# A turn of the loop fewer, with 32 tokens' keys and values made beside it, head norms summed by VectorE alone, and a new order of operations

**Trace summary.** The page is one execution under the profiler, slowest core; times in us unless marked ns, Lnnn a source line. Parts: engine busy times, 40 slices in busy tenths (PEclk is TensorE's granted clock), DMA queues, the critical chain, the costliest instruction groups (busy, mean ns, idle before and its releaser), DMA issues.

```text
span 479.4 us, 12101 instructions; the slowest of 8 cores (474.8 to 479.4 us)
## 1 busy us (share of the span) xinstructions
PE 422.2 (88%) x4599; PEld 336.6 (70%) x4599; DVE 360.9 (75%) x799; ACT 332.7 (69%) x598; POOL 332.8 (69%) x254
## 2 busy tenths in 40 slices
PE   2877779799999998998799989999899999999684
PEld 2644567578778786786687867778677777787663
DVE  4796893878878868888667887887978878878332
ACT  2670134579778778887688977878778778777542
POOL 7599176596696786967959678696696786756200
PEclk9957576999999999999989999999999999999887
DMA  6863531145364461562617625266154443241300
GB/s 168 226 222 115 163 97 37 45 89 125 98 133 99 117 185 60 119 138 85 133 45 223 146 78 133 76 192 175 47 133 116 152 90 93 42 133 57 77 1 16
DMA packets 24775, 53.66 MB, mean 112 GB/s; under 512 B 2800, under 2 KB 7024, under 8 KB 24720
## 3 DMA queue, kind: packets, MB, share of 16 engines
q1 hardware_dynamic: 24720, 52.91, 42.0%
HBM read 42.08 MB, written 10.81 MB: 110 GB/s over the span
## 4 chain that ended last, share of the span: by engine, by line
PE 53%; POOL 19%; issue 12%; DVE 8%; ACT 5%; DMA 2%; SPq 1%; POOLq 0%; DVEq 0%
PE ps L837 11%; PE ps L850 11%; POOL u L378 7%; PE ps L899 6%; PE ps L961 6%; PE ps L941 6%; POOL u L393 5%; PE ps L1000 4%; PE ps L1009 2%; POOL sq L386 2%; ACT pr L599 2%; DMA tr<-in_x 2%; POOL tabl L367 2%; POOL frs L398 1%; POOL fdiag L403 1%
## 5 line engine op out<-in xcount | busy, mean ns | idle before, releaser
L1310 DVE TENSOR_TENSOR tr<-ps,tabl 128x1024 f32<-128x1024 f32 x80 | 96.2, 1222 | 42.2 <-ACT sq L567 42.1
L393 POOL TENSOR_TENSOR u<-u,rn 128x1024 f32<-128x1024 f32 x40 | 75.3, 1904 | 73.7 <-DVE rn L1090 73.7
L378 POOL TENSOR_TENSOR u<-tr 128x512 f32<-128x512 f32 x80 | 100.8, 1276 | 12.8 <-DVE tr L1310 12.8
L567 ACT ACTIVATE sq<-ps 128x512 f32<-128x512 f32 x80 | 47.8, 599 | 50.5 <-PE ps L837 48.4
L837 PE MATMUL ps<-whi,xs 128*128 128x512 f32 x240 | 78.1, 408 | 0.0
L837 PE MATMUL ps<-wlo,xs 128*128 128x512 f32 x120 | 57.7, 481 | 4.5 <-issue 2.9
L837 PEld LDWEIGHTS ps<-whi,xs 128*128 128x128 f32 x240 | 47.5, 198 | 9.6 <-issue 2.9
L595 ACT ACT_TABLE_LOAD x40 | 51.3, 1283 | 0.7
L386 POOL TENSOR_TENSOR sq<-sq 128x1024 f32<-128x1024 f32 x20 | 47.5, 2373 | 5.0 <-ACT sq L567 5.0
L591 ACT ACTIVATE kT<-ps 64x512 f32<-64x512 f32 x80 | 47.2, 589 | 2.2 <-PE ps L850 0.8
L961 PE MATMUL ps<-od,wo 128*128 128x128 f32 x320 | 44.4, 282 | 0.7 <-ACT od L609 0.7
(11 more groups left out here) (188 smaller groups left out, 846.0 us busy)
## 6 DMA issues: line engine op xcount, KB each, us to landing
vf<-v_scratch SPq DMA_DIRECT2D x80, 256.0 KB, 5.1
v_scratch<-vs SPq DMA_DIRECT2D x20, 512.0 KB, 2.6
wraw<-in_wqkv SPq DMA_DIRECT2D x18, 512.0 KB, 8.0
wo<-in_wo SPq DMA_DIRECT2D x6, 512.0 KB, 7.2
w<-in_w SPq DMA_DIRECT2D x6, 341.0 KB, 7.6
w<-in_w SPq DMA_DIRECT2D x6, 192.0 KB, 8.6
od<-in_w SPq DMA_DIRECT2D x3, 341.0 KB, 4.0
tr<-in_x SPq DMA_DIRECT2D x3, 256.0 KB, 8.0
```

The lines of the kernel that those rows point to most:

```text
L378: pool.tensor_tensor(uh[:, j, :, :, lo], th[:, j, :, 0, :, lo], th[:, j, :, 1, :, hi], ALU.add).then_inc(added, 1)
L393: pool.tensor_tensor(x, x, rn[:, g % 2, j * H:(j + 1) * H].unsqueeze(2).broadcast_to([P, H, DH]), ALU.mult).then_inc((q_normed, k_normed)[ ...
L567: act.activation(sq[:, c * 512:c * 512 + 512], ps[:, QK_BANK[c], :], ACT.Square).then_inc(squared, 1)
L1310: v.tensor_tensor(tr[:, c, :, :].rearrange("p s (h d) -> p s h d", d=DH), q, cs, ALU.mult).then_inc(rotated, 1)
```

**Old kernel.**

| what | before |
|---|---|
| time, median of 3 (lowest to highest) | 480.18 us (478.65 to 481.09) |
| the profiled execution | 481.02 us |
| its span, slowest core (all cores) | 479.4 us (474.8 to 479.4) |
| TensorE busy | 422.2 us, 88% |
| VectorE busy | 360.9 us, 75% |
| ScalarE busy | 332.7 us, 69% |
| GpSimd busy | 332.8 us, 69% |
| `ffn_normalise`, once in each turn: first and last start | 106.4 and 469.5 us, 20 of them |

**Computes.**

```python
def attn_layer(x, Wqkv, qs, ksc, Wo):          # DIM 128, 16 heads of 64, WINDOW 32
    q, k, v = split(x @ Wqkv)                  # 3 x 1024 columns
    q, k = l2norm(q) * qs, l2norm(k) * ksc     # per head, over 64 columns
    q = q * cos * scale + rotate_half(q) * sin * scale
    k = k * cos / scale + rotate_half(k) * sin / scale
    # each window of 32 queries sees its own 32 keys and the 32 before, masked to a reach of 32
    out = local_attention(q, k, v)
    return out @ Wo
for i in range(6):
    x = attn_layer(shift_tokens(x), Wqkv[i], q_scale[i], k_scale[i], Wo[i]) + x
    x = ffn_layer(shift_tokens(x), ln_g[i], ln_b[i], W1[i], b1[i], W2[i], b2[i]) + x
```

**Patch.** Layer 1 loses its first tile, so that there are 19 turns, and a core hands out 247 tokens in place of 249 (the first core 319 in place of 305). The second tile of layer 1 still needs keys and values of the 32 tokens ahead of it. These are made by operations of their own beside the turns g = 1 to 4 (`light_*`), from the unsplit weights, and put where `carry_k` and the scratch had them. The tables are scaled by tile, only for the tiles in use. `fold_squares` is gone: VectorE sums the 64 squares of each head, in two operations of 16 heads. The order of operations in the loop is a new one on all four engines.

```diff
-THREE = 4
-OWN = (NT - 1) * P - (THREE - 1) * REACH - W - 1
+THREE = 5
+OWN = (NT - 1) * P - (THREE - 1) * REACH - 1
...
+TABLE_PIECES = [[(0, 2), (2, NT)], [(1, 3), (3, NT)]] + [[(t, t + 1) for t in range(1, NT)] for _ in range(2, LAYERS)]
+AFTER = INDEX[(1, 1)]
+LW = 2 * W
...
 (sync)
+                if g == AFTER:
+                    sp.wait_ge(l_v_evac, 1)
+                    for a in range(2):
+                        sp.dma_start(v_scr[P:P + W, a * HP * DH:(a + 1) * HP * DH], qm[LW + W * a:LW + W * a + W, 0:512]).then_inc(l_v_stored, 16)
+                    sp.wait_ge(l_v_stored, 32)
...
 (gpsimd)
-            def fold_squares(g):
-                sh = sq[:, :].rearrange("p (h s d) -> p h s d", s=2, d=DH // 2)
-                pool.wait_ge(squared, 4 * g + 4)
-                pool.tensor_tensor(sh[:, :, 0, :], sh[:, :, 0, :], sh[:, :, 1, :], ALU.add).then_inc(folded, 1)
+            def light_add():
+                pool.wait_ge(l_rotated, 1)
+                lu, lt = light_u.rearrange("p (h d) -> p h d", d=DH), light_tr[0:LW, :, :].rearrange("p s (h d) -> p s h d", d=DH)
+                for x in range(2):
+                    lo, hi = slice(32 * x, 32 * x + 32), slice(32 - 32 * x, 64 - 32 * x)
+                    pool.tensor_tensor(lu[:, :, lo], lt[:, 0, :, lo], lt[:, 1, :, hi], ALU.add).then_inc(l_added, 1)
+            def light_unit():
+                ...
+                pool.tensor_tensor(light_rn, light_ss, exponent[0:LW, :].broadcast_to([LW, 8]), ALU.pow).then_inc(l_inv, 1)
+                ...
+                pool.tensor_tensor(lu, lu, light_rn.unsqueeze(2).broadcast_to([LW, 8, DH]), ALU.mult).then_inc(l_normed, 1)
...
             for g in range(-4, G + 1):
+                if live(g):
+                    unit(g, 1)
+                if live(g + 3):
+                    table_half(g + 3)
+                if live(g + 1):
+                    add_halves(g + 1, 0, 0)
                 if live(g + 4):
-                    table_half(g + 4)
+                    weights(g + 4)
                 if live(g + 1):
                     add_halves(g + 1, 0, 1)
                 if live(g - 1):
                     ffn_inv_deviation(g - 1)
                     ffn_diagonal(g - 1)
                 if live(g + 1):
-                    fold_squares(g + 1)
                     add_halves(g + 1, 1, 0)
                     add_halves(g + 1, 1, 1)
                     unit(g + 1, 0)
-                    unit(g + 1, 1)
-                if live(g + 4):
-                    weights(g + 4)
-                if live(g + 2):
-                    add_halves(g + 2, 0, 0)
...
 (scalar)
+            def light_out():
+                act.wait_ge(l_projected, 1)
+                act.activation(light_v, ps[LW:P, O_BANK[0], :], ACT.Copy).then_inc(l_v_evac, 1)
+                act.wait_ge(tabs_ready, 4)
+                act.wait_ge(l_rotated, 1)
+                act.activation(light_sq, ps[0:LW, O_BANK[0], :], ACT.Square).then_inc(l_squared, 1)
+            def light_keys():
+                ...
             def carry_k(g):
+                if g == AFTER:
+                    return
...
 (tensor)
+            def light_project():
+                pe.wait_ge(f_x, 2)
+                for j in range(1, PARTS):
+                    pe.wait_ge(in_wqkv[j], 32)
+                pe.wait_ge(rotated, 4 * AFTER - 1)
+                for c in range(4):
+                    mm = pe.matmul(ps[W * c:W * c + W, O_BANK[0], :], xT[:, 1 + P - W:1 + P], wraw[:, INNER + 512 * c:INNER + 512 * c + 512], start=True, stop=True)
+                mm.then_inc(l_projected, 1)
+            def light_transposes():
+                pe.wait_ge(l_normed, 1)
+                pe.wait_ge(f_x, 2 * AFTER - 2)
+                for j in range(4):
+                    mm = pe.transpose(ps[:, A_BANK, LW * j:LW * j + LW], light_u[:, P * j:P * j + P], ident[0:LW, 0:LW])
+                mm.then_inc(l_trans, 1)
...
             def values(g, b):
+                if g == AFTER - 2 and b == 0:
+                    pe.wait_ge(l_squared, 1)
+                    pe.wait_ge(l_v_evac, 1)
...
 (vector)
+            def light_rotate():
+                ...
+                v.tensor_tensor(light_tr[0:LW, :, :].rearrange("p s (h d) -> p s h d", d=DH), k, cs, ALU.mult).then_inc(l_rotated, 1)
+            def light_sums():
+                v.wait_ge(l_squared, 1)
+                v.tensor_reduce(light_ss, light_sq.rearrange("p (h d) -> p h d", d=DH), AX, ALU.add).then_inc(l_summed, 1)
...
-            def square_sums(g):
-                v.wait_ge(folded, g + 1)
-                v.tensor_reduce(ss[:, :], sq[:, :].rearrange("p (h s d) -> p h s d", s=2, d=DH // 2)[:, :, 0, :], AX, ALU.add).then_inc(sq_summed, 1)
+            def square_sums(g, j):
+                v.wait_ge(squared, 4 * g + 2 * j + 2)
+                v.tensor_reduce(ss[:, j * H:(j + 1) * H], sq[:, j * INNER:(j + 1) * INNER].rearrange("p (h d) -> p h d", d=DH), AX, ALU.add).then_inc(sq_summed, 1)
...
 (the rest: the new order of the loops of ScalarE, TensorE and VectorE, of which VectorE's end of a turn is)
+                if live(g + 3):
+                    rotate(g + 3, 0)
+                    rotate(g + 3, 1)
+                    square_sums(g + 3, 0)
+                    rotate(g + 3, 2)
+                if live(g + 1):
+                    add_x(g + 1)
+                if live(g + 3):
+                    square_sums(g + 3, 1)
```

More of the change, by code:

```diff
@@ L178, in program @@
         pick4 = sb("pick4", [P, 4])
-        rowsum = sb("rowsum", [P, 32, 4])
+        light_tr = sb("light_tr", [P, 2, 512])
+        light_small = sb("light_small", [P, 2, 8])
+        rowsum = light_tr[:, 0, 0:P].rearrange("p (q c) -> p q c", c=4)
+        light_tab = silu_row
+        light_u = qm[0:LW, 0:512]
+        light_v = qm[LW:P, 0:512]
+        light_sq = scl[0:LW, 0:2, :].rearrange("p l c -> p (l c)")
+        light_ss, light_rn = (light_small[0:LW, j, :] for j in range(2))
         sign, size = (prod[:, 2 * D:4 * D], fg[:, 0:2, :].rearrange("p k n -> p (k n)"))
@@ L219, in program @@
             sem(n) for n in ("f_bsum", "f_bias", "f_gate", "f_a", "f_gelu", "f_ag", "f_y", "f_x"))
+        l_tab, l_tab_ready, l_projected, l_squared, l_v_evac, l_v_stored, l_rotated, l_summed, l_guarded, l_inv, l_added, l_normed, l_trans, l_k_evac = (
+            sem(n) for n in ("l_tab", "l_tab_ready", "l_projected", "l_squared", "l_v_evac", "l_v_stored", "l_rotated", "l_summed", "l_guarded",
+                             "l_inv", "l_added", "l_normed", "l_trans", "l_k_evac"))
         edge_link, back_trans, y_scaled, y_ready, out_done = (sem(n) for n in ("edge_link", "back_trans", "y_scaled", "y_ready", "out_done"))
@@ L238, in live, with table_count @@
             return 0 <= g < G
+        def table_count(L, t):
+            return sum(len(p) for p in TABLE_PIECES[:L]) + 1 + sum(t1 <= t for _, t1 in TABLE_PIECES[L])
         def needs(g):
@@ L295, in load_wqkv @@
                 sp.wait_ge(w_low, PARTS * (L - 1) + j + 1)
+                if L == 2 and j:
+                    sp.wait_ge(l_projected, 1)
                 sp.dma_start(part(wraw, j), part(wqkv_d[L * P:L * P + P, :], j)).then_inc(in_wqkv[j], 16)
@@ L316, in _ @@
             sp.wait_ge(mod_mm, 2)
+            for j in range(2):
+                sp.dma_start(light_tab[W * j:W * j + W, :], tab_d[P - W:P, 2 * DH:4 * DH]).then_inc(l_tab, 16)
             sp.wait_ge(kv_done, GROUPS)
@@ L378, in add_halves @@
                 pool.tensor_tensor(uh[:, j, :, :, lo], th[:, j, :, 0, :, lo], th[:, j, :, 1, :, hi], ALU.add).then_inc(added, 1)
+                if g == AFTER - 1 and (j, x) == (1, 1):
+                    light_add()
+                elif g == AFTER and (j, x) == (1, 1):
+                    light_unit()
                 if g == 0 and (j, x) == (0, 0):
                     deviations(7, 1, NT - 1)
-            def fold_squares(g):
-                sh = sq[:, :].rearrange("p (h s d) -> p h s d", s=2, d=DH // 2)
-                pool.wait_ge(squared, 4 * g + 4)
-                pool.tensor_tensor(sh[:, :, 0, :], sh[:, :, 0, :], sh[:, :, 1, :], ALU.add).then_inc(folded, 1)
             def unit(g, j):
@@ L393, in unit @@
                 pool.tensor_tensor(x, x, rn[:, g % 2, j * H:(j + 1) * H].unsqueeze(2).broadcast_to([P, H, DH]), ALU.mult).then_inc((q_normed, k_normed)[j], 1)
+            def light_add():
[5 more added lines that the diff above has]
+            def light_unit():
+                pool.wait_ge(l_summed, 1)
+                pool.tensor_scalar(light_ss, light_ss, NORM_GUARD, None, ALU.max).then_inc(l_guarded, 1)
+                pool.wait_ge(l_guarded, 1)
+                pool.tensor_tensor(light_rn, light_ss, exponent[0:LW, :].broadcast_to([LW, 8]), ALU.pow).then_inc(l_inv, 1)
+                pool.wait_ge(l_inv, 1)
+                pool.wait_ge(l_added, 2)
+                lu = light_u.rearrange("p (h d) -> p h d", d=DH)
```

(115 more changed lines are left out.)

88 lines of the change are left out of this document (13 added, 75 removed).

**Effect.** New time over old: 0.9737, so faster.

The changed kernel takes 467.99 us (467.43 to 468.54, 4 runs) where the kernel before took 480.63 us beside it: ratio 0.9737, 95% interval 0.9694 to 0.9781, or 12.6 us less. The profiled execution took 468.54 us; its slowest core spans 465.7 us, the others 463.6 to 465.3. Executions in which the cores of one die ran some per cent longer at a lower granted clock are left out of every time and ratio here.

What follows compares the result with a forecast made beforehand. TensorE was taken to set the loop's pace, with room of 60 us or more on VectorE and GpSimd. Sum: 480.2 - 19.1 + 2.5 - 3.5 = 460.1 us; predicted 460 us, between 453 and 468.

Steps and rivals of the forecast that it cites:

- The missing turn: Taken from the full stretch of the loop, start and drain unchanged, it should bring back a whole turn: -19.1 us.
- The work on the 32 tokens: Beside the loop, once across three turns: rotation, four projections, evacuations, short sum, scaling, a borrowed PSUM bank; +2.5 us in sum.
- The new order: In the loop, TensorE idles about 1 us a turn; a better order wins a fifth of about 17 us, -3.5 us.
- The tables scaled by tile: On GpSimd, which has room: they only ease that engine and bring nothing.
- The fold off GpSimd: Each turn GpSimd loses 2.37 us, VectorE gains 1.2 us, reaching about 17.3 us, still under TensorE's 18.1.
- 16.1 us of VectorE work in a turn: VectorE's claimed work per turn before the change, about 16.1 us, to which 1.2 us was added.
- The rival: In all 19 turns VectorE delivers to TensorE 1.2 us later, order wins nothing: 486.4 us; chance of slower 0.03.

**Why the forecast held in direction, and fell short by 8 us.**

The forecast was 460 us, between 453 and 468, and the kernel took 467.99: within the range, at its very edge. That it stayed inside is luck: of the three terms of the sum one held, one was under half of what it measured, and one had the wrong sign. **The kernel got faster because it has a turn fewer.** The kernel before with 19 turns and nothing else changed had a ratio of 0.9603, 19.1 us less than before. The new kernel kept 12.6 us of that. What it gave back is seen best between the least disturbed cores, that is those with the shortest span of their execution:

| kernel | least disturbed core | median core | slowest core |
|---|---|---|---|
| before | 474.8 | 475.6 | 479.4 |
| 19 turns, old order, no work on the 32 tokens | 455.8 | 458.9 | 464.1 |
| 19 turns, new order, VectorE's sums, no such work | 457.8 | 458.7 | 465.5 |
| the changed kernel | 463.6 | 464.7 | 465.7 |

(Spans of the profiled executions, us.) The steps of the sum, one by one:

- **The missing turn, -19.1 us.** Right within what can be told: -19.1 us in the time (-17.6 to -20.6), -19.0 us on the least disturbed core, -16.7 us on the median core. Of the -19.0 us, 1.5 us is the last turn of that core, 14.9 and not 16.4 us.
- **The work on the 32 tokens, +2.5 us.** This term was mis-sized. The estimate was for making keys and values of the 32 tokens beside the loop. The three turns in which that is done take 22.0, 19.9 and 21.3 us, and 19.4, 18.9 and 19.1 without the work: 5.8 us, and 7.4 us on the three cores where the clock fell as well. The estimate counted operations, and named one wait, for the borrowed PSUM bank, without a price of its own; the transposes of the keys it did not name. What came on top are waits at the places where they were put: TensorE stood 1.38 us for a rotation that had to free the borrowed PSUM bank ahead of the projection (1.06 us of matmuls), and 1.53 us for the evacuation of the keys ahead of the scores. With the transposes and the evacuation of the keys moved ahead by a few operations, the last of the three turns fell to 19.9 or 20.0 us on every core and the ratio from 0.9737 to 0.9693 (0.9663 to 0.9723, where the intervals overlap). The wait ahead of the projection was only read from the trace, not taken away.
- **The new order, -3.5 us.** The sign was right for the turns, wrong for the whole. From the first to the last start of the normalise that each turn has once, it wins 2.0 us (338.3 us, not 340.3). But before the loop is full it loses 3.7 us, and the forecast hadn't looked there: the first tile's two sums of squares and its first inverse-norm steps stand ahead of its last rotation on VectorE, and behind that rotation wait the first branch's residual and everything that the second tile is projected from. With the sums behind the rotation for this one tile, the transposes that wait for it on TensorE started at 68.4 and not at 71.7 us, and the ratio fell to 0.9683. The tables scaled by tile, which the forecast put at nothing, are part of the new order in every run and have no measurement of their own.
- **The fold off GpSimd, VectorE 1.2 us a turn fuller but under TensorE: no cost.** Right in the new order only. In the old order the same sums made each turn 19.6 us and the kernel 8.2 us slower, with VectorE busy for 148.6 of 180 us in the middle of the loop. And with the fold back in the new order the kernel took 488.03 us, 18.9 us more, with GpSimd busy for 133.7 of 180 us. Neither engine was full in either case; the busy shares, from which the forecast argued, couldn't tell this. The order and the engine that sums belong together, as far as the one place shows at which the fold was put back. The new pair, without the work on the 32 tokens, has a ratio of 0.9703 where the old pair has 0.9603: it is the slower one in the time, and equal to it on the median core (458.7 and 458.9 us). The forecast's 16.1 us of VectorE work in a turn of before is also a slip: 258.00 us in 320 us of turns of 19.1 us are 15.4 us. With 1.2 us more that is 16.6, and the changed kernel's steady turns have 196.74 / 12 = 16.4 us.
- **The rival, that VectorE delivers 1.2 us late in each of 19 turns, 486 us.** It didn't come: steady turns are 19.15 us. It came in part, 0.4 us a turn on average (348.2 us from the first to the last normalise, not 340.3), in the old order with VectorE's sums. VectorE's own work there grew by less than the sums: the operation behind them, which keeps them above a lower limit, takes 0.23 us, where it took 0.72 us in the kernel before, beside the fold. Why is not shown.

The terms as measured on the least disturbed core are -19.0 + 5.8 + 2.0 = -11.2 us, and on the median core -16.7 + 6.0 - 0.2 = -10.9 us; from 479.4 to 465.7 us the slowest core gained 13.7 us, and the time 12.6. The difference is that before, one core was 4.6 us behind the least disturbed one, and after, 2.1 us. That the slowest core hid most of the work on the 32 tokens is the same thing seen again: without that work, one core fell 7.7 us behind the least disturbed one, in two turns of 22.4 and 22.0 us. It was no single accident. In all three executions without the work that count, the slowest core is 6.1 to 7.7 us behind the least disturbed one; it is 4.8 to 8.3 us behind in four with 19 turns in the old order, 1.6 to 6.6 us in 13 of the kernel before, and 2.0 to 3.8 us in four of the changed kernel. Why the changed kernel is spared is open.

**What to carry to other kernels.**

Work put beside a full loop cost more here by what it made the bottleneck wait than by what it occupied: its last step has to be done before the bottleneck's other inputs are, so that it never is what is waited for. A new order of a loop is also a new order of its fill; look at the first iteration by itself, above all where the setup's last results stand behind an operation that was moved. And don't credit "an operation moved to an engine with room" by busy shares: try it with the order that it is meant for. Taking the fold off GpSimd cost 8 us in one order, and putting it back cost 19 in the other.

**What the runs showed of the hardware.**

TensorE at times stands at an instruction all of whose inputs are ready: 2.44 us on core 7 of the changed kernel without the 32 tokens' work, 2.89 us on core 1 of the kernel before, at about 237 us, and 3.44 us on core 4 of the old order with 19 turns. Other cores stand at the same instruction of the same kernel, but for less: 1.79 and 1.24 us on cores 2 and 4 of the kernel before, 1.28 and 1.01 us on cores 0 and 3 without the 32 tokens' work, 0.88 to 1.52 us on three cores of the old order with 19 turns, and 0.97 to 1.51 us on four of the old order with VectorE's sums.

In all these 14 cases one packet of the DMA queue that the profile calls "instruction" starts 2.3 to 3.0 us before the engine goes on, and the packet before it is 17 to 21 us back; on core 3 of the kernel before, which does not stand, they come 10 us apart there. So the traces point to TensorE standing there for its own instructions, whose transfer is late; no experiment shows it. What makes it late, and why on some cores only, is not shown. In the profiled execution of the changed kernel there is no such pause of over 0.7 us between 108 and 445 us.

Behind the four longest pauses, 1.79 us and more, the granted clock is at half, the level of 1.2 GHz; behind the ten of 0.88 to 1.52 us it stays full. On core 1 of the kernel before the turn took 22.2 us, where 19.7 us is usual, and the two turns on core 7 without the 32 tokens' work took 6.4 us more than they do on other cores. The Trainium skill, "TensorE: Matmul & The Clock Gate", Part 1 (What's actually happening), says that the throttled state is the default and that activity releases it; the trace agrees, as the clock came back each time while the engine went on working. Other short waits did go with a fall: behind a wait of 1.51 to 1.53 us for the keys the clock fell on cores 4, 5 and 7 of the changed kernel and stayed full on the other five, which made the same turn 22.9 and 21.3 us. And at the end of the loop, where TensorE has waits in every turn, the clock fell earlier on some cores than on others: it is 0.93 on average from 438 to 453 us on core 0 and 0.84 on core 1, whose last turn takes 15.7 us and not 14.4 us.

With a time taken from the slowest of eight cores, an improvement of about 6 us on the other cores can nearly vanish behind one such pause: ratio 0.9703 without the 32 tokens' work, 0.9737 with it.
